# A four-layer graph network on one core: message stages without the turn back, node tiles moved to layer 4

### Which function is being tuned?

```python
edge_index = jnp.stack([src, dst])
x = _layernorm(x + L0(x, ...))   # gated sums of differences over edges, then a 64x64 FFN with ReLU
x = _layernorm(x + L1(x, ...))   # one-head edge softmax; logits use 2nd and 3rd moments over edges
x = _layernorm(x + L2(x, ...))   # four-head attention with a self loop on every node, mean of heads
x = _layernorm(x + L3(x, ...))   # edge MLP of [x_i, x_j - x_i], maximum over the edges of a node
return x
```

### What was edited?

Message stages 1 and 2 no longer turn their result back: `back_pe` and `back_dve` leave their pipelines. Node stage 2 and layer 4 load the stored table rows tile by tile from the end, transpose them, mask them and scan them backwards into XD ("h walks down"). Node stage 2 gathers straight into XS from the last tile to the first, subtracts XD there (so that message stage 2 needs no difference) and multiplies XD by `keep` there; the logits are 16 rows in place of 24. Message stage 1 adds the own state on VectorE in place of four more centring matmuls. Message stage 2 keeps the weights of all four heads in four buffers. Of the 48 node tiles of node stage 2, every second one (24) moves to layer 4, where they run during the gathers; the stream and the scatter wait until they are stored. The scale stage becomes the opening of layer 0, the moments join softmax 1, the run flags are made in the lookup stage, and one more group of eight gathers is issued in the set-up.

```diff
-        EARLY = 5
+        EARLY = 6
...
-                sp.wait_ge(S("mask_tiles"), 64)
...
-                for t, lo in ((L, 0), (T, K), (LO, 2 * K))[:N_PARTS]:
+                for t, lo in ((L, 0), (LO if own else T, K)):
...
                 if not own:
-                    link(dve.tensor_scalar(row_low[:, :], row_more[:, :], -1.0, BIG, A.add, A.mult))
-                    whole_runs()
...
+                    moments_vector(dve)
...
-                pipelined(pe, S3, None, message, None, partial(norm_pe_sum, pe), partial(back_pe, pe), unrolled=True)
+                pipelined(pe, S3, None, message, None, partial(norm_pe, pe), unrolled=True)
...
                     seg_scan(dve, S3, s, par, k, W[par][8], at(SAME, s))
-                keeping(dve, S3)
-                pipelined(dve, S3, None, message, summed, partial(norm_dve, dve), partial(back_dve, dve, step=3))
+                    dve.wait_ge(T("summed"), k)
+                    dve.tensor_tensor(W[par][4], W[par][7], at(XD, s), A.add).then_inc(T("u"), 1)
+                pipelined(dve, S3, None, message, summed, partial(norm_dve, dve))
...
-                nodes_vector(dve, S4, NODES, (2, pass_back(dve, S4)), unrolled=True)
+                def differ(T, s, par, k):
...
+                    dve.tensor_tensor(at(XS, r), P[4 * par + 1][:, :], at(XD, r), A.subtract).then_inc(S4(f"differ{par}"), 1)
+                def back(T, s, par, k):
...
+                    dve.scalar_tensor_tensor(back_bank(par), at(MORE, r), 0.0, back_bank(par), A.is_equal, A.mult).then_inc(S4(f"kept{par}"), 1)
...
+                    dve.tensor_tensor_scan(at(XD, r)[:, ::-1], at(MORE, r)[:, ::-1], back_bank(par)[:, ::-1], start, A.mult, A.add).then_inc(S4(f"back{par}"), 1)
+                nodes_vector(dve, S4, NODES, (2, back), (3, differ), unrolled=True, does=(0, 2))
...
-                nodes_tensor(pe, S4, NODES, (2, states), (3, logits))
+                nodes_tensor(pe, S4, NODES, (1, turn), (2, states), (3, logits), (4, own), unrolled=True, does=(0, 2))
...
-        WB = lambda par, g: P[4 * par + (3, 2, 3, 2)[g]][:, :]
-        KEPT = lambda par, g: (XN, GB)[g % 2][:, par, :]
+        WB = lambda par, g: P[4 * par + (3, 1, 3, 1)[g]][:, :]
+        spare = src_wide[:, :].bitcast(F32).rearrange("p (a c) -> p a c", a=2)
+        KEPT = lambda par, g: (XN[:, par, :], GB[:, par, :], W[par][8], spare[:, par, :])[g]
...
-                    dve.tensor_tensor(DIFF, at(XS, s), at(XD, s), A.subtract).then_inc(T("diff"), 1)
...
-                    dve.scalar_tensor_tensor(W[par][4], P[4 * par + 1][:, :], bias2, F, A.add, A.add).then_inc(T("u"), 1)
-                keeping(dve, S5)
-                pipelined(dve, S5, None, message, summed, partial(norm_dve, dve, far=True), partial(back_dve, dve))
+                    dve.scalar_tensor_tensor(W[par][4], at(XD, s), bias2, F, A.add, A.add).then_inc(T("u"), 1)
+                pipelined(dve, S5, None, message, summed, partial(norm_dve, dve, steps=(3, 5)))
...
-                    pe.matmul(P[4 * par + 1][:, :], keep[:, :], at(XD, s), start=True, stop=True).then_inc(T("own"), 1)
...
-                pipelined(pe, S5, None, message, None, partial(norm_pe, pe, far=True), partial(back_pe, pe))
+                pipelined(pe, S5, None, message, None, partial(norm_pe, pe, step=2))
...
+                def load(T, s, par, k):
...
+                    sp.dma_start(GA[:, par, :], rows_of(table[3], ((NS - 1) - s) * SE)).then_inc(S6(f"row{par}"), 16)
+                nodes_sync(sp, S6, NODES, (0, load), does=(1, 3), unrolled=True)
+                sp.sem_inc(S6("nodes_stored"), 1)
...
+                pool.wait_ge(S6("nodes_stored"), 1)
                 for s in range(NS):
                     pool.wait_ge(S6(f"emb{s % 2}"), s // 2 + 1)
...
+                nodes_vector(dve, S6, NODES, (2, back), unrolled=True, does=(1, 3))
+                dve.wait_ge(S6("nodes_stored"), 1)
+                dve.sem_inc(S6("streams"), 2)
...
+                nodes_tensor(pe, S6, NODES, (1, turn), unrolled=True, does=(1, 3))
+                pe.wait_ge(S6("streams"), 2)
```

More of the change, by code:

```diff
@@ L96, in pipelined, with sparse, paced @@
         slot(t, None)
-def paced(eng, S, nodes, owns, unrolled=False, lent=False):
+ALL = (0, 1, 2, 3)
+def sparse(does, par):
+    return sum(m % 2 == par for m in does) == 1
+def paced(eng, S, nodes, owns, unrolled=False, does=ALL):
     def slot(first, i):
@@ L104, in slot @@
             n = first - d
-            if n >= 0 and stage is not None and not (lent and n % 4 == 1):
+            if n >= 0 and stage is not None and n % 4 in does:
                 at_n, turn = (n, 0) if i is None else (4 * i + n, 2 * i)
                 turn = turn + (n // 2 + 1)
-                if lent and n % 4 == 3:
+                if sparse(does, n % 2):
                     turn = (0 if i is None else i) + (n // 4 + 1)
@@ L594, in norm_act, with norm_dve @@
             act.activation(small[:, par, 8:16], small[:, par, 0:8], ACT.Sqrt, scale=1.0 / D, bias=eps_t).then_inc(T("deviation"), 1)
-        def norm_dve(dve, T, s, par, k, free="stored", into=None, far=False):
-            yield 2
+        def norm_dve(dve, T, s, par, k, free="stored", into=None, far=False, steps=(2, 4)):
+            yield steps[0]
             dve.wait_ge(T("square"), k)
             dve.tensor_reduce(small[:, par, 0:8], rows(W[par][5]), AX, A.add).then_inc(T("variance"), 1)
-            yield 4
+            yield steps[1]
             dve.wait_ge(T("deviation"), k)
@@ L704, in node_pe0, with node_pe1 @@
             pe.sem_inc(T("xn_free"), 1)
-        def node_pe1(lent, pe, T, n, par, k, Y):
+        def node_pe1(does, pe, T, n, par, k, Y):
             yield 0
             pe.wait_ge(T("vt"), k)
-            back = 1 if lent and par else 2
+            back = 1 if sparse(does, par) else 2
             if not (isinstance(k, int) and k <= back):
@@ L780, in only, with nodes_of, nodes_sync @@
             return [stage and of_node(stage) for stage in stages]
-        def nodes_sync(sp, S, base, *owns, lent=False):
+        def nodes_of(par, count, does):
+            return sum(n % 2 == par and n % 4 in does for n in range(count))
+        def nodes_sync(sp, S, base, *owns, does=ALL, unrolled=False):
             def load(T, n, par, k, Y):
@@ L786, in store @@
             def store(T, n, par, k, Y):
-                if is_last(n, base):
+                if is_last(n, base) and (n - 1) % 4 in does:
                     yield 2
@@ L794, in nodes_sync, with nodes_tensor, nodes_scalar, nodes_vector @@
                 sp.sem_inc(S(f"out_stored{par}"), 16)
-            paced(sp, S, only(base, load, None, None, None, None, store), owns, lent=lent)
+            paced(sp, S, only(base, load, None, None, None, None, store), owns, unrolled, does)
             count = min(NODES, NG + 1 - base)
             for par in range(2):
-                sp.wait_ge(S(f"out_stored{par}"), 16 * ((NS // 2 if lent and par else (count + 1 - par) // 2) + 1))
-        def nodes_tensor(pe, S, base, *owns, unrolled=False, lent=False):
+                sp.wait_ge(S(f"out_stored{par}"), 16 * (nodes_of(par, count, does) + 1))
+        def nodes_tensor(pe, S, base, *owns, unrolled=False, does=ALL):
             for par in range(2):
                 pe.sem_inc(S(f"xn_free{par}"), 1)
[L803 to L809, removed]
+            paced(pe, S, only(base, None, partial(node_pe0, pe), partial(node_pe1, does, pe)), owns, unrolled, does)
+        def nodes_scalar(act, S, base, *owns, does=ALL):
+            paced(act, S, only(base, None, partial(node_act0, act), partial(node_act1, act), partial(node_act2, act), partial(node_act3, act)), owns, does=does)
+        def nodes_vector(dve, S, base, *owns, unrolled=False, does=ALL):
+            paced(dve, S, only(base, None, None, None, partial(node_dve2, dve), partial(node_dve3, dve)), owns, unrolled, does)
         def softmax_rows(block, S, logits, weights, K, slope, own):
@@ L925, in _ @@
                 if not own:
[L926 to L929, removed]
+                    moments_tensor(pe)
                 for r in range(2):
@@ L1033, in edge @@
                     yield 2
+                    if is_tile(s, 0):
+                        dve.wait_ge(SA("mask_tiles"), 64)
                     dve.wait_ge(T("v"), k)
@@ L1112, in _, with link @@
                 pipelined(dve, SA, None, lookup, edge, norms)
+                flags = [0]
+                def link(ins):
+                    flags[0] += 1
+                    ins.then_inc(SA("flags"), 1)
+                    dve.wait_ge(SA("flags"), flags[0])
+                link(dve.tensor_scalar(row_low[:, :], row_more[:, :], -1.0, BIG, A.add, A.mult))
+                for i, mask in enumerate((row_neg, row_low, row_same, row_more)):
+                    link(dve.tensor_reduce(red[:, 8 + i:9 + i], mask[:, :], AX, A.min))
+                    link(dve.tensor_copy(runs[:, i * HEADS:(i + 1) * HEADS], red[:, 8 + i:9 + i].to_broadcast([128, HEADS])))
```

(145 more changed lines are left out.)

188 lines of the change are left out of this document (66 added, 122 removed).

### What does the profiler show before the change?

One profiled execution on the slowest core, in us unless ns is written; L12 is line 12 of the kernel. 1 busy time (PEld: TensorE's weight loads), 2 busy tenths in 40 slices (PEclk: granted clock), 3 DMA queues, 4 the chain that ended last, 5 costly groups with the idle time before them and its releaser, 6 DMA issues. The chain is left out here.

```text
span 2330.4 us, 24465 instructions
## 1 busy us (share of the span) xinstructions
PE 1356.8 (58%) x6038; PEld 818.4 (35%) x6038; DVE 1486.2 (64%) x3234; ACT 760.7 (33%) x1600; POOL 1343.7 (58%) x1384
## 2 busy tenths in 40 slices
PE   0566644545776588885587777725998255555000
PEld 0344433333443344442344545512444132332000
DVE  2677766665777667776676788866888755555000
ACT  0232322223666456663121555521333011111000
POOL 6777777755777477772000777720000677777776
PEclk9866666667889899998798999967999577776555
DMA  5543433322222233331011444410001111100000
GB/s 128 197 130 107 126 109 95 100 83 74 79 80 73 67 98 105 99 105 51 28 48 57 125 130 136 132 54 22 35 34 38 26 26 26 26 20 19 22 21 20
DMA packets 117601, 171.99 MB, mean 74 GB/s; under 512 B 36000, under 2 KB 42484, under 8 KB 117268
## 3 DMA queue, kind: packets, MB, share of 16 engines
q1 hardware_dynamic: 68804, 120.38, 15.3%
q0 software_dynamic: 43904, 43.81, 9.2%
q10 hardware_dynamic: 4816, 6.88, 0.8%
HBM read 85.39 MB, written 86.79 MB: 74 GB/s over the span
## 5 line engine op out<-in xcount | busy, mean ns | idle before, releaser
L518 POOL DMA_INDIRECT GA<-table,look_i x588 | 579.0, 985 | 414.9 <-PEq L1635 181.0
L1788 POOL DMA_INDIRECT XS<-table,look_i x196 | 193.4, 987 | 342.7 <-SPq L1783 283.2
L1794 POOL DMA_INDIRECT out_x<-XS,seg_i x196 | 193.0, 985 | 62.4 <-issue 62.4
L292 POOL DMA_INDIRECT XD<-in_x,dst_i x196 | 187.4, 956 | 68.2 <-issue 59.5
L292 POOL DMA_INDIRECT XS<-in_x,src_i x196 | 187.7, 958 | 62.6 <-issue 59.5
L591 ACT ACTIVATE work<-P 128x512 f32<-128x512 f32 x100 | 59.6, 596 | 415.8 <-PE P L557 326.6
L557 PE MATMUL P<-center,work 128*128 128x128 f32 x600 | 110.3, 341 | 130.9 <-DVE work L1844 123.5
L541 DVE TENSOR_TENSOR_SCAN work<-SAME,work,P 128x512 f32<-128x512 f32 (+1 forms) x72 | 92.0, 1278 | 107.2 <-PE P L963 104.3
L557 PEld LDWEIGHTS P<-center,work 128*128 128x128 f32 x600 | 94.9, 241 | 160.9 <-issue 137.8
L524 PE MATMUL P<-ident,XS 128*128 128x128 f32 x200 | 54.1, 426 | 124.1 <-DMA XD<-in_x,dst_i 77.0
L715 PE MATMUL P<-center,work 128*128 128x128 f32 x680 | 97.6, 287 | 46.5 <-ACT work L721 32.7
(11 more groups left out here) (377 smaller groups left out, 3535.0 us busy)
## 6 DMA issues: line engine op xcount, KB each, us to landing
table<-work SPq DMA_DIRECT2D x175, 256.0 KB, 2.4
XN<-in_x SPq DMA_DIRECT2D x98, 256.0 KB, 2.7
out_x<-work SPq DMA_DIRECT2D x85, 256.0 KB, 2.3
GA<-table,look_i POOLq DMA_INDIRECT x588
XN<-in_src_pad SPq DMA_DIRECT2D x13, 512.0 KB, 4.9
table<-cols ACTq DMA_DIRECT2D x1, 6400.0 KB
src_wide<-in_src_pad SPq DMA_DIRECT2D x12, 512.0 KB, 5.1
out_x<-GB SPq DMA_DIRECT2D x13, 256.0 KB, 2.0
```

What stands on the lines that cost most here:

```text
L292: pool.indirect_dma_start(buf[:, s * HW + j * D:s * HW + (j + 1) * D], None, a["x"], bass.IndirectOffsetOnAxis(ap=look[:, s * 8 + j:s * 8 ...
L518: pool.indirect_dma_start(GA[:, par, j * D:(j + 1) * D], None, table_k, bass.IndirectOffsetOnAxis(ap=look[:, s * 8 + j:s * 8 + j + 1], axis=0)
L1788: pool.indirect_dma_start(XS[:, s * HW + j * D:s * HW + (j + 1) * D], None, table[3], bass.IndirectOffsetOnAxis(ap=look_i[:, s * 8 + j:s * ...
L1794: pool.indirect_dma_start(out, bass.IndirectOffsetOnAxis(ap=seg_i[:, s * 8 + j:s * 8 + j + 1], axis=0), XS[:, s * HW + j * D:s * HW + (j + ...
```

### How long did it take before?

| | before |
|---|---|
| median of 3 runs | 2335.55 us |
| the profiled execution: its time, its span | 2332.22 us, 2330.4 us |
| busy: PE, DVE, ACT, POOL | 1356.8, 1486.2, 760.7, 1343.7 us |
| mean granted TensorE clock | 0.805 of full speed |
| chain that ended last, by line | POOL XS L1788 8%, POOL out_x L1794 8% |
| layer 4: 196 gathers, then 196 scatters | 193.4 and 193.0 us busy; the first scatter starts at 2066.89 us |
| GpSimd idle between the set-up's gathers and the next stage's | 8.72 us, until 54.81 us |

### What was predicted before the run?

Stages run in sequence, with GpSimd setting the pace in three gather or scatter stages and two stretches without its work between. 25 + 33 + 8 + 12 + 2 + 7 - 5 = 82 us off 2335.55 gives 2253 us, between 2234 and 2282.

### What happened to the run time?

Faster: a run takes 3.4% less time than it did.

The changed kernel takes 2258.48 us (median of 4 runs, 2257.38 to 2259.18) against 2335.94 us for the kernel before in the same series: a ratio of 0.9664 (95% interval 0.9648 to 0.9681). It lies inside the predicted range, 5 us above the predicted 2253 us.

The account below looks back on a forecast made before the run.

Parts of the forecast that it names:

- That GpSimd sets the pace of the gather and scatter stages: Gather and scatter stages: GpSimd limits them, node stage 2 by 0.3 us issue gaps, so added work costs little if it fits.
- The forecast 5 us of cost: Layer 4: 5 us allowed for running 24 added node tiles within its 254 us of gathering.
- the estimated 8 us a tile: Layer 4: each of the 24 moved node tiles was estimated to take 8 us during the gathers.
- The feared late stream: Layer 4: slow node tiles start the edge stream about 110 us after the gathers, 2365 us in all; any slowdown 0.06.
- Message stage 1, 25 us: Message stage 1: fewer TensorE matmuls and transposes, one VectorE pass exchanged; 0.8 us for 25 tiles plus a drain slot, 25 us.
- Message stage 2, 33 us: Message stage 2: TensorE and VectorE both full and both relieved; 7.9 us a tile becomes about 6.8, with drain 33 us.
- The joined stages: Stage joins save barriers and serial steps: 8 us before layer 0, 12 around moments and softmax 1, 2 in softmax 2.
- 7 from the set-up's gap: After set-up: eight gathers move into the 8.72 us gap, saving 7 us of it.

### Why was the prediction right, and where its steps were not?

The main cause of the 3.4% is that the two message stages lost their turn back (four transposes on TensorE and one masked pass on VectorE for each tile) and message stage 2 its keep matmul and its difference pass as well, and that what replaced them runs under GpSimd's gathers: the two stages are 13.5 and 35.1 us shorter, 48.6 of 73.4 us. With the turn back put back into message stage 2 alone, the kernel went from a ratio of 0.9664 to 0.9762 and the time without GpSimd work around that stage grew by 22.7 us; with it put back into message stage 1 alone, to 0.9706 and by 7.2 us.

*That GpSimd sets the pace of the gather and scatter stages, so that work added there is free*: right. Node stage 2's 196 gathers still follow each other at the issue gap, and took 247.1 us in place of 252.6, though the walk down and the keep matmul came in. Layer 4 without its 24 node tiles took a ratio of 0.9676 against 0.9664: they cost nothing. The forecast 5 us of cost did not come (layer 4 is 1.3 us shorter), and the estimated 8 us a tile was 6.7 us by the spacing of the stores in the trace. The feared late stream did not come either, with little to spare: the stream finished its last tile at 2225.64 us, 13.0 us before GpSimd's first scatter of it at 2238.63 us; without the node tiles that distance is 131.1 us.

*Message stage 1, 25 us, because four of eight centring matmuls and the transposes leave TensorE, and VectorE exchanges one pass for another*: this is the step that failed; it gave 13.5 us. The matmuls were given part of the 0.8 us a tile that the reduction waited, and their 68.0 us are two rows that overlap: together they kept TensorE busy for 42.9 us. Put back, with VectorE's new addition taken out, they made the kernel faster still (ratio 0.9598, the stage 17.6 us shorter), and the reduction did not wait at all. What it had waited for is the order in TensorE's queue: the transposes of a finished tile stood ahead of the next tile's centring and themselves waited for VectorE's normalised tile. The two lines of the kernel before, from 1140 to 1260 us, that show it:

```profile
L524 PE MATMUL P<-ident,work 128*128 128x128 f32 x88 | 14.4, 287 | 20.5 <-DVE work L606 20.5
...
L524 PEld LDWEIGHTS P<-ident,work 128*128 128x128 f32 x88 | 9.2, 140 | 38.7 <-DVE work L606 38.7
```

TensorE stood 20.5 us (22 tiles, 0.9 us each) ahead of the transposes, a loop from VectorE through TensorE and ScalarE back to VectorE. The Trainium skill (PSUM — Partial Sum Buffer, Engine vs sequencer instructions) says that matmuls start and complete in program order; the trace agrees, since the centring matmuls that were ready began only after those transposes (in one tile the scan that they read had ended by 1187.5 us, the transposes began at 1190.56 us and the centring at 1191.05 us). The matmuls were a part of this loop: while the transposes stayed, exchanging four of them for the addition made the stage 5.9 us shorter (145.3 to 139.4 us). Without the turn back VectorE is the limit, so the pass exchanged was not neutral: the addition costs 0.7 us a tile, and the masked pass that left had stood in the wait for ScalarE's root, which came back as 8.1 us in 22 tiles. With the turn back gone and all eight matmuls kept, the stage takes 114.3 us in place of 145.3. That the transposes and not the masked pass closed the loop is read from the rows; no run put back one without the other.

*Message stage 2, 33 us, because both TensorE and VectorE are full and both lose work*: right in size (35.1 us, the period from 7.9 to 6.5 us), and the cause is borne out for TensorE and in part for VectorE. One VectorE pass of 684 ns a tile added alone made the stage only 3.3 us longer, so one of the two lost passes could have stayed at that price. Both could not: with the one pass back VectorE had no gap left at 6.58 us a tile, and a second would by estimate bring it to about 7.2 us (passes follow each other every 0.6 us). With the turn back put back a tile took 7.21 us at full clock, and the 0.73 us more are about TensorE's 0.66 us of transposes. With two weight buffers in place of four the time stayed (0.9676), so keeping all four heads' weights did not pay by itself. The turn back accounts for 22.7 us in one profile, a part of them a lower clock; the rest was not run alone. The keep matmul that left took 1.14 us a tile (20.3 us over 17.75 tiles), which is more than the rest, but TensorE now waits 0.55 us a tile for ScalarE's copy between its spread matmuls, where it did not wait before (1640 to 1780 us):

```profile
L1746 PE MATMUL P<-GA,spread 24*128 24x512 bf16 x72 | 21.6, 379 | 0.0
```

*The joined stages, 8 before layer 0, 12 around the moments, 2 in softmax 2, and 7 from the set-up's gap*: 29 us forecast, 16.2 by the same stretches (2.5, 6.1, 5.2 and 2.4). The barriers went, but the run flags' nine small operations (2.7 us) now lengthen the lookup stage's end, and the scale's chain still stands ahead of layer 0's first work. The gap after set-up shrank only from 8.72 to 5.44 us, because the eight gathers moved there themselves end only at 56.05 us. These sizes were read from the two traces; no run undid them one by one.

That the sum came out near is partly luck. The overestimates (12 us in message stage 1, 13 us in the joins) and the underestimates (layer 4 6 us, node stage 2 5.5 us, layer 0 2.6 us, message stage 2 2 us) partly met: 82 us forecast, 77.5 us between the medians, 73.4 us between the two profiled spans.

### What carries over to other kernels?

An engine whose queue holds an instruction that waits for the end of another engine's chain closes a loop, and everything behind it pays: look at the idle time ahead of a transposing or copying line before blaming the longer line that follows it. Read it in the matmul row (20.5 us in message stage 1 before); idle time ahead of a weight load can pass while earlier matmuls run, as with the turn back put back into message stage 2, where 13.3 us stood ahead of the loads and 1.0 us ahead of the matmuls. When a stage is balanced between two engines, add a spare pass to one of them: what it costs short of its full length is what that engine had in hand (here 3.3 us for 17.1 us of VectorE passes). That says what one pass is worth, not two. Work is free under a stage that is bound by issue, but write down how much slack it leaves, counted to the instruction that needs the result: here the 24 moved node tiles left 13.0 of 131.1 us, at about 5 us a tile.

### What did the runs show of the hardware that was not expected?

GpSimd's indirect gathers are not all equally long, and the load beside them does not explain it. In node stage 2 the mean of one went from 983 ns (1285 to 1525 us, VectorE busy 192.84 of 240 us, DMA at 129 GB/s) to 957 ns (1258 to 1495 us, VectorE busy 145.77 of 237 us, 107 GB/s). The lines of GpSimd in these stretches, first of the kernel before, then of the changed one:

```profile
L518 POOL DMA_INDIRECT GA<-table,look_i x187 | 183.9, 983 | 57.0 <-issue 57.0
```

```profile
L1628 POOL DMA_INDIRECT XS<-table,look_i x188 | 179.9, 957 | 57.3 <-issue 57.3
```

Over 196 gathers that is 5.1 of the stage's 5.5 us. It looks as if a lighter stage made them shorter, but layer 4 goes the other way: there the mean fell from 982 ns (1820 to 2060 us, VectorE busy 141.89 of 240 us, 26 GB/s) to 966 ns (1748 to 1985 us, VectorE busy 170.26 of 237 us, 103 GB/s), beside more VectorE work and more transfers, and without the 24 node tiles it was 972 ns. In node stage 2 the gathers also changed their target (XS in place of GA) and their order (from the last tile to the first). The cause stays open.
